# Running sums of a graph layer kept as two interleaved chains per partition instead of one

**Trace summary.** How to read it: one execution, slowest core, us unless ns; L and a number is a source line. 1 busy time by engine, 2 the same in 40 slices (tenths; PEclk the granted TensorE clock), 3 DMA queues, 4 the chain that set the end, 5 groups by cost and what they waited for, 6 DMA issues and landing times. The chain is left out here.

```text
span 8692.5 us, 53360 instructions
## 1 busy us (share of the span) xinstructions
PE 2488.0 (29%) x11750; PEld 2099.4 (24%) x11750; DVE 3744.4 (43%) x7364; ACT 1912.1 (22%) x3038; POOL 5982.9 (69%) x6228
## 2 busy tenths in 40 slices
PE   8553000000050000000014000000002789999964
PEld 6442000000040000000013000000002678888853
DVE  7676656533443333333334333333334512212236
ACT  0111212122242222222224222222221112222222
POOL 0277777777767777777776777777776467777751
PEclk9999999999985555555557555555556789999987
DMA  2355555566676666666666666666667632222249
GB/s 73 109 194 196 207 199 207 199 211 211 211 229 209 207 209 211 211 211 211 209 214 221 209 211 211 211 211 209 207 208 238 192 72 65 65 69 65 64 126 280
DMA packets 586920, 1580.55 MB, mean 182 GB/s; under 512 B 134856, under 2 KB 373780, under 8 KB 548020
## 3 DMA queue, kind: packets, MB, share of 16 engines
q1 hardware_dynamic: 306900, 896.47, 28.0%
q0 software_dynamic: 278608, 668.34, 26.7%
q10 hardware_dynamic: 1296, 14.68, 0.4%
HBM read 819.25 MB, written 759.77 MB: 182 GB/s over the span
## 5 line engine op out<-in xcount | busy, mean ns | idle before, releaser
L890 POOL DMA_INDIRECT acc<-feature_table,staged_indices x4608 | 4416.9, 959 | 1805.8 <-issue 1717.1
L968 DVE SCALAR_TENSOR_TENSOR ps<-ps,keep_within_node,acc 128x256 f32<-128x256 f32 x4689 | 2310.0, 493 | 3280.7 <-DMA acc<-feature_table,staged_indices 2766.7
L845 ACT COPY acc<-ps 128x1024 f32<-128x1024 f32 (+1 forms) x787 | 796.5, 1012 | 3205.5 <-DVE ps L968 3203.4
L1285 POOL DMA_INDIRECT acc<-attention_table,idx x1024 | 992.4, 969 | 336.6 <-issue 336.6
L930 PE MATMUL ps<-work,carry_from_partition 128*128 128x256 f32 x4 | 2.4, 713 | 3941.4 <-ACT work L845 3941.4
L930 PEld LDWEIGHTS ps<-work,carry_from_partition 128*128 128x128 f32 x4 | 1.0, 312 | 3942.2 <-ACT work L845 3942.2
L845 ACT COPY work<-ps 128x1024 f32<-128x1024 f32 (+1 forms) x386 | 390.2, 1011 | 1522.5 <-DVE ps L968 1522.4
L1368 PE MATMUL ps<-work,onehot 128*128 128x256 f32 x3136 | 702.8, 380 | 35.2 <-DMA work<-x_normed_t 35.2
L1358 PE MATMUL ps<-work 128*128 128x256 f32 x3136 | 702.7, 380 | 0.0
L1368 PEld LDWEIGHTS ps<-work,onehot 128*128 128x128 f32 x3136 | 597.5, 191 | 116.3 <-issue 35.3
L1358 PEld LDWEIGHTS ps<-work 128*128 128x128 f32 x3136 | 597.3, 191 | 81.1
(11 more groups left out here) (325 smaller groups left out, 2711.6 us busy)
## 6 DMA issues: line engine op xcount, KB each, us to landing
unning_features_of_edges<-acc SPq DMA_DIRECT2D x195, 2048.0 KB, 7.7
unning_features_of_edges<-work SPq DMA_DIRECT2D x96, 2048.0 KB, 7.8
acc<-feature_table,staged_indices POOLq DMA_INDIRECT x4608, 2.8
expert_rows<-acc SPq DMA_DIRECT2D x196, 256.0 KB, 2.3
onehot<-feature_table SPq DMA_DIRECT2D x147, 256.0 KB, 4.3
acc<-expert_rows SPq DMA_DIRECT2D x25, 1024.0 KB, 8.0
feature_table<-acc SPq DMA_DIRECT2D x98, 256.0 KB, 3.9
work<-expert_rows SPq DMA_DIRECT2D x24, 1024.0 KB, 8.1
```

The costliest lines, as they stand in the source:

```text
L845: nc.scalar.copy(sums_out[slot][:, 4 * j:4 * j + w].rearrange("p c f -> p (c f)"), ps[:, b:b + 2].rearrange("p a f -> p (a f)")[:, 0:w * D ...
L890: nc.gpsimd.indirect_dma_start(out=rows_in[r][:, k], out_offset=None, in_=table, in_offset=bass.IndirectOffsetOnAxis(ap=staged[:, r, k:k + ...
L968: nc.vector.scalar_tensor_tensor(state[k % HELD], state[(k - 1) % HELD if k else before], keep1[:, c + k:c + k + 1], rows_in[r][:, k], ALU ...
L1285: nc.gpsimd.indirect_dma_start(out=rows[:, i % 2, c], out_offset=None, in_=gat_table, in_offset=bass.IndirectOffsetOnAxis(ap=idx[1][:, i * ...
```

**Old kernel.**

- device time, median of 3: 8696.96 us (8690.36 to 8700.1)
- profiled execution: 8694.19 us, span 8692.5 us
- POOL (GpSimd) busy: 5982.9 us (69%)
- DVE (VectorE) busy: 3744.4 us (43%)
- gathers of the layers' loops (L890): 4608, 4416.9 us busy, mean 959 ns, 1805.8 us idle before them
- columns summed in PSUM (L968): 4689, 2310.0 us busy, mean 493 ns, 3280.7 us idle before them
- last VectorE instruction of the preparation (L742): starts at 360.37 us, 0.21 us
- first gather of layer 0: starts at 376.95 us

**Task.**

```python
def _gcn_layer(x, src, dst, norm, W, b, n_nodes):
    h = x @ W
    msg = h[src] * norm[:, None]
    out = jax.ops.segment_sum(msg, dst, num_segments=n_nodes)
    return out + b
...
x = jax.nn.gelu(_gcn_layer(x_piece, src, dst, norm, W1, b1, n_nodes))
x = jax.nn.gelu(_gcn_layer(x, src, dst, norm, W2, b2, n_nodes))
x = _gcn_layer(x, src, dst, norm, W3, b3, n_nodes)
```

**Modification.** Each partition's edges are now two runs of 782 edges (1,564 columns in all instead of 1,563), and the running sums are two chains: columns are gathered and summed in turn, one of the first run, one of the second, so each sum depends on the one two instructions back. The last chunk has 4 columns instead of 3. Stores of a chunk write two stretches of 8 columns for each partition instead of one of 16. Each of the 256 runs has its own carry (four matrix products of 128x128 by 128x256 instead of one) and its own fix row, so two fix gathers and two fix writes replace one of each. The preparation computes these for both runs, and one more block of zero rows is written.

```diff
@@ -15,7 +15,7 @@
 SRC_BITS = 14
 NO_DST = 255
 LAPS = 24
-LAST = (16, 8, 3)
+LAST = (16, 8, 4)
 BIG = -3.0e38
 KEY_BASE = 1 << 30
 EPS = 1e-5
@@ -47,7 +47,8 @@
     RW = HE + 2 * NH
     CH = HE + NH
     E1, E2 = src.shape[0], edges2.shape[1]
-    C1 = -(-E1 // P)
+    H1 = -(-E1 // (2 * P))
+    C1 = 2 * H1
     E1P = P * C1
     REST1 = E1 - (P - 1) * C1
     COLS2 = E2 // P
@@ -61,7 +62,7 @@
     x1_dram = nc.dram_tensor("x_after_gnn", (NB * P, D), F32).ap()
     xnt_dram = nc.dram_tensor("x_normed_t", (NB, P, KD * P), F32).ap()
     key_dram = nc.dram_tensor("sorted_keys", (P * 2048,), I32).ap()
-    sums_dram = nc.dram_tensor("running_features_of_edges", (E1P + 2 * P, D), F32).ap()
+    sums_dram = nc.dram_tensor("running_features_of_edges", (E1P + 3 * P, D), F32).ap()
     first_dram = nc.dram_tensor("target_scores_at_first_edges", (E2 + NB * P, NH), F32).ap()
     run_dram = nc.dram_tensor("running_sums_of_edges", (E2 + P, RW), F32).ap()
     y_dram = nc.dram_tensor("expert_rows", (NB * P, NE, D), F32).ap()
@@ -100,8 +101,8 @@
         part = sb("partition_number", [P, 1])
         idx = [sb("idx1", [P, C1], I32), sb("idx2", [P, COLS2], I32)]
         keep1 = sb("keep_within_node", [P, C1])
-        carry_from = sb("carry_from_partition", [P, P])
-        fix_at = sb("row_of_leading_run", [P, 1], I32)
+        carry_from = sb("carry_from_run_to_run", [P, 2, 2, P])
+        fix_at = sb("rows_of_leading_runs", [P, 2], I32)
         take1 = sb("last_edge_of_gnn_node", [P, NB], I32)
         staged = sb("staged_indices", [P, 4, U], I32)
         unsorted_i = sb("unsorted_flag", [P, 1], I32)
@@ -529,10 +530,11 @@
             follow_i = area(1, I32)
             pi, bits_i = area(1, I32), area(8, I32)
             bits, flips, t2 = area(8), area(8), area(2)
-            down, up, heads = area(P), area(P), area(P)
+            down, up, heads, lower_or_same = area(P), area(P), [area(P), area(P)], area(P)
             cnt, tot, incl, base, begin, has, t, shift = (area(NB) for _ in range(8))
-            one = [area(1) for _ in range(11)]
-            prev, cont, nxt, nof, firstf, last, fixable, tt0, tt1, breaks, whole = one
+            prev, cont, nxt, nof, firstf, last, fixable, tt0, tt1, whole = (area(2) for _ in range(10))
+            breaks = area(1)
+            by_run = lambda v: v.rearrange("p (h c) -> p h c", h=2)
             assert at[0] <= second.dump_at
             spare = onehot[:].rearrange("p a u m -> p (a u m)")
             keys = [spare[:, j * CK:(j + 1) * CK] for j in range(2)]
@@ -652,7 +654,7 @@
                     for c in range(1, CHUNKS):
                         load_x(sp, c)
                     sp.dma_start(acc[0:TAIL, (NB - 1) * D:NB * D], x[(NB - 1) * P:N]).then_inc(s_xc[CHUNKS - 1], 16)
-                    for j in range(2):
+                    for j in range(3):
                         sp.dma_start(sums_dram[E1P + j * P:E1P + (j + 1) * P].rearrange("p (a f) -> p a f", f=P),
                                      zeros[:].unsqueeze(1).broadcast_to([P, D // P, P])).then_inc(s_z, 16)
                     for c in range(CHUNKS):
@@ -662,7 +664,7 @@
                         at = slice(c * PER * P, (c + 1) * PER * P)
                         sp.dma_start(table[at].rearrange("(b p) f -> p b f", p=P),
                                      acc[:, c * PER * D:(c + 1) * PER * D].rearrange("p (b f) -> p b f", f=D)).then_inc(s_tw, 16)
-                    sp.wait_ge(s_z, 32)
+                    sp.wait_ge(s_z, 48)
                     sp.wait_ge(s_tw, 16 * CHUNKS)
 
                 @block.vector
@@ -698,32 +700,45 @@
                     link(nc.vector.memset(up, 0.0))
                     nc.vector.tensor_copy(down[:, 1:P], ident[:, 0:P - 1])
                     nc.vector.tensor_copy(up[:, 0:P - 1], ident[:, 1:P])
+                    nc.vector.tensor_tensor(lower_or_same, lower[:], ident[:], ALU.add)
                     link(nc.vector.tensor_copy(dst_f, dst_i))
-                    nc.vector.tensor_copy(heads, dst_f[:, 0:1].broadcast_to([P, P]))
-                    nc.vector.tensor_copy(begin[:, 0:1], dst_f[:, 0:1])
-                    nc.vector.tensor_copy(begin[:, 1:2], dst_f[:, C - 1:C])
-                    nc.vector.tensor_scalar(last, dst_f[:, C - 1:C], 1.0, None, ALU.add)
-                    nc.vector.memset(keep[:, 0:1], 0.0)
-                    link(nc.vector.tensor_tensor(keep[:, 1:C], dst_f[:, 1:C], dst_f[:, 0:C - 1], ALU.is_equal))
+                    node, kept, number = by_run(dst_f), by_run(keep), by_run(column)
+                    first_node, last_node = begin[:, 0:2], begin[:, 2:4]
+                    for h in range(2):
+                        nc.vector.tensor_copy(heads[h], node[:, h, 0:1].broadcast_to([P, P]))
+                        nc.vector.tensor_copy(first_node[:, h:h + 1], node[:, h, 0:1])
+                        nc.vector.tensor_copy(last_node[:, h:h + 1], node[:, h, H1 - 1:H1])
+                        nc.vector.tensor_scalar(last[:, h:h + 1], node[:, h, H1 - 1:H1], 1.0, None, ALU.add)
+                        nc.vector.memset(kept[:, h, 0:1], 0.0)
+                    link(nc.vector.tensor_tensor(kept[:, :, 1:H1], node[:, :, 1:H1], node[:, :, 0:H1 - 1], ALU.is_equal))
                     dve.sem_inc(s_sh, 1)
-                    link(nc.vector.tensor_reduce(nof, keep[:, 1:C], AX.X, ALU.min))
-                    link(nc.vector.scalar_tensor_tensor(dst_f[:, 1:C], keep[:, 1:C], 2.0 * C, column[:, 1:C],
+                    link(nc.vector.tensor_reduce(nof, kept[:, :, 1:H1], AX.X, ALU.min))
+                    link(nc.vector.scalar_tensor_tensor(node[:, :, 1:H1], kept[:, :, 1:H1], 2.0 * C, number[:, :, 1:H1],
                                                         ALU.mult, ALU.add))
-                    link(nc.vector.tensor_reduce(firstf, dst_f[:, 1:C], AX.X, ALU.min))
-                    nc.vector.tensor_scalar(tt0, firstf, -1.0, float(C - 1), ALU.add, ALU.min)
+                    link(nc.vector.tensor_reduce(firstf, node[:, :, 1:H1], AX.X, ALU.min))
+                    for h in range(2):
+                        nc.vector.tensor_scalar(tt0[:, h:h + 1], firstf[:, h:h + 1], -1.0, float((h + 1) * H1 - 1),
+                                                ALU.add, ALU.min)
                     dve.wait_ge(s_shd, 1)
-                    link(nc.vector.tensor_copy(prev, ps[:, 4, 0:1]))
-                    link(nc.vector.scalar_tensor_tensor(carry_from[:], ps[:, 3, 0:P], begin[:, 1:2], lower[:], ALU.is_equal, ALU.mult))
+                    nc.vector.tensor_copy(prev[:, 1:2], last[:, 0:1])
+                    link(nc.vector.tensor_copy(prev[:, 0:1], ps[:, 4, 0:1]))
+                    for of in range(2):
+                        for to in range(2):
+                            earlier = lower_or_same if (of, to) == (0, 1) else lower[:]
+                            nc.vector.scalar_tensor_tensor(carry_from[:, of, to], ps[:, 3, to * P:(to + 1) * P],
+                                                           last_node[:, of:of + 1], earlier, ALU.is_equal, ALU.mult)
                     link(nc.vector.tensor_scalar(tt1, prev, -1.0, None, ALU.add))
-                    link(nc.vector.tensor_tensor(cont, begin[:, 0:1], tt1, ALU.is_equal))
+                    link(nc.vector.tensor_tensor(cont, first_node, tt1, ALU.is_equal))
                     dve.sem_inc(s_sh, 1)
+                    nc.vector.tensor_copy(nxt[:, 0:1], cont[:, 1:2])
                     dve.wait_ge(s_shd, 2)
-                    link(nc.vector.tensor_copy(nxt, ps[:, 4, 1:2]))
+                    link(nc.vector.tensor_copy(nxt[:, 1:2], ps[:, 4, 1:2]))
                     link(nc.vector.tensor_tensor(whole, nof, nxt, ALU.mult))
                     link(nc.vector.tensor_scalar(whole, whole, -1.0, 1.0, ALU.mult, ALU.add))
                     link(nc.vector.tensor_tensor(fixable, cont, whole, ALU.mult))
-                    link(nc.vector.scalar_tensor_tensor(tt0, part[:], float(C), tt0, ALU.mult, ALU.add))
-                    link(nc.vector.tensor_scalar(tt1, part[:], float(E1P + P), None, ALU.add))
+                    link(nc.vector.scalar_tensor_tensor(tt0, part[:].broadcast_to([P, 2]), float(C), tt0, ALU.mult, ALU.add))
+                    nc.vector.tensor_scalar(tt1[:, 0:1], part[:], float(E1P + P), None, ALU.add)
+                    link(nc.vector.tensor_scalar(tt1[:, 1:2], part[:], float(E1P + 2 * P), None, ALU.add))
                     link(nc.vector.tensor_tensor(tt0, tt0, tt1, ALU.subtract))
                     link(nc.vector.tensor_tensor(tt0, tt0, fixable, ALU.mult))
                     link(nc.vector.tensor_tensor(tt0, tt0, tt1, ALU.add))
@@ -748,10 +763,11 @@
                     nc.tensor.matmul(ps[:, 6, 0:NB], ones[:], cnt, start=True, stop=True)
                     nc.tensor.matmul(ps[:, 6, NB:2 * NB], lower[:], cnt, start=True, stop=True).then_inc(s_pre, 1)
                     pe.wait_ge(s_sh, 1)
-                    nc.tensor.transpose(ps[:, 3, 0:P], heads, ident[:])
```

(92 more changed lines are left out.)

**Effect.** New time over old: 1.0088, so slower.

The changed kernel takes 8769.32 us (median of 8, 8766.49 to 8777.31) against 8692.37 us before (also a median of 8): ratio 1.0088, 95% interval 1.0077 to 1.0099, slower by about 77 us. The forecast was 8708 us. The profiled execution has a span of 8770.9 us against 8692.5 us, 78.4 us more.

The account below looks back on a forecast made before the run. The prediction took GpSimd's gathers, not VectorE, to set the pace in all three layers' loops. About 3.1 us a layer, 9 us for three, plus 1 to 2 us for stores gave +11 us: 8708 us, range 8692 to 8728 us.

Parts of the forecast that it names:

- a faster VectorE can only save time off the path: Loops of the three layers: GpSimd sets the pace, so two chains shorten only VectorE's part, almost all off the path.
- its sum of 11 us: Whole kernel: about 9 us at three layer ends plus 1 to 2 us for stores, +11 us or 0.13%.
- denser work on VectorE slowing GpSimd: Gathers of all layers: 10 ns more on each of 4692 gives about 8755 us; chance 0.18 for slower overall.
- 46 us: Layer 0's 1536 loop gathers: their extra 30 ns each, 975 against 945 ns, hold 46 us in all.
- Layer ends: End of each layer: extra gather net 0 to +0.5 us, fix +2.8 us; about 3.1 us a layer, 9 us for three.
- the stores: Stores of running sums: different store stretches and the wider last store cost +1 to +2 us in all.
- The extra gathers, less what the shorter sums gave back: Each layer's end: one more gather costs 1.25 us, shorter sums return about that; net 0 to +0.5 us.
- Preparation: Before the first gather: some 3 us extra VectorE work is hidden, its last instruction ending 16 us earlier.

**Why the prediction was wrong.**

**Measured cause.** The change made the kernel 77 us slower (8769.3 against 8692.4 us), and 64.6 us of it is in the gathers of layer 0, which VectorE holds up for longer. GpSimd issues 1,564 gathers there, one behind the other, and their rate is the layer's time; whatever lengthens a gather lengthens the kernel. While VectorE works on two SBUF operands (the sorting work that runs between the sums in layer 0 only) a gather that comes up is held until that operation, or in some cases the next one, ends. Time so held (what the gathers take beyond 0.946 us each) was 59.4 us before and 124.0 us after, nearly all of it (54.0 and 118.9 us) with two kinds of such operations, bf16 comparisons and the min and max of the sort. The two chains bring this about: with only the dependency waits of the sums put back in layer 0, the changed kernel took 8705.5 us with 58.8 us held, and with only the sums' spacing changed in the kernel before (each sum takes up the running sum of two instructions back and waits only for that, so its results leave out every second edge, with the same amount of work) it took 8766.3 us with 125.5 us held.

**That a faster VectorE can only save time off the path: wrong, and this is the step that failed.** The forecast read from layer 1 that VectorE has time to spare (606 of 1000 us idle before the sums) and from that took two chains to touch nothing but VectorE's part; its sum of 11 us has no term for the gathers of layer 0. The idle time was real, and in layers 1 and 2 the effect is indeed zero (945 ns a gather, before and after). But in layer 0 the two engines are tied by more than semaphores. The 64 pairs of bf16 comparisons of the sorting work held gathers for 25.9 us before and 72.9 us after, with 64 gathers held in both kernels: not more gathers, but longer, 1.14 us each instead of 0.41. In the old kernel each was let go when the first comparison of the pair ended; in the new one 47 gathers that came up during the first stayed held to the end of the second. The sort's min and max operations, two in a row as well, held gathers for 28.1 us before and 46.0 us after, and for 27.3 us in the run with the waits back. There no gather was held past the operation during which it came up; with the sums' new spacing more of them came up during the max (73 instead of 56), and earlier in it, so that each was held 0.40 us instead of 0.15. So 47.0 us of the rise are with the comparisons, about 42 of them by late release (47 gathers, 0.89 us from the end of the first to the end of the second), and 17.9 us are a matter of where the sort's operations fall against the gathers.

The Trainium skill ("SBUF — State Buffer", section "🔬 SBUF: two separate sides") describes the shared port pair of VectorE and GpSimd as an exclusive lock, and a DMA issued from GpSimd as starved of descriptors while VectorE has the pair. Its section "Who interferes with whom" adds that a VectorE instruction with two SBUF inputs contends with GpSimd instructions that read SBUF, and one with at most one SBUF input, outside the two-port modes, does not. The trace agrees on both: the comparisons, with two SBUF inputs, hold gathers, and layers 1 and 2, whose sums read one SBUF tensor and PSUM, leave every gather at 945 ns. That section of the Trainium skill also tells of a probe in which `tensor_tensor` did not stall a DMA; here the comparisons are `tensor_tensor` and held gathers for 72.9 us, and the measurement decides. By the Trainium skill's section on the two sides the wait ends with VectorE's instruction; here 47 gathers that came up during the first comparison waited through the next one too, up to 1.98 us, and there too the measurement decides.

**Why a held gather stays held into the second comparison: only partly known.** The first explanation, that the pairs merely fall elsewhere against the gathers, failed: with one more sum before each pair in the changed kernel, some gathers came up 0.98 to 1.00 us after the first comparison's start, where the old kernel had 0.96 to 0.99, and were held to the end of the second all the same; the kernel took 8778.9 us. With a wait on that extra sum every one of the 64 held gathers was let go at the end of the first, and the time fell to 8730.5 us (one run; the kernel before took 8702.6 us beside it). VectorE ran the same 7,444 instructions in both, so its load isn't the reason either. What the runs show is that a pause of VectorE among the sums since the last pair (a wait on a predecessor, or a wait for rows) goes with early release, and an unbroken row of operations with late release, with 4 exceptions in 448 gathers of eight kernels. Why a pause that lies before the pair matters for the boundary inside it was not found.

**A rival that the forecast named, denser work on VectorE slowing GpSimd, was the right one, with the wrong size and place.** It quoted layer 0's 975 ns against 945, and put a hypothetical 10 ns on every gather of three layers, 8755 us, with 0.18 for slower in all. The rise is 41 ns on each of layer 0's 1,564 gathers (64.6 us) and nothing in layers 1 and 2. The trace of before held what was needed to take it more seriously: layer 0's gathers were already held for 59 us, each to the end of a VectorE operation, where the forecast counted 46 us, and a change of VectorE's rhythm there could not be taken as neutral.

**Layer ends: right in kind, low by a few us.** The forecast put the second fix gather, the second fix write, the wider addition and the extra gather at 3.1 us a layer, 9 us in all, and the stores at 1 to 2 us. The ends grew by 3.0, 3.4 and 4.4 us, and the extra gathers add 1.25 us each. Over the three layers, from the fix gather to the first node gather it took 8.4 us more, as forecast. From the last store to the fix gather it took 3.9 us more, against 1 to 2 us for the stores, and this term was too small. The extra gathers, less what the shorter sums gave back, made 2.2 us, against 0 to 1.5 us. In layer 1 the shorter sums did give back most of one (the last store was issued 5.87 us after the last gather instead of 6.95); VectorE had been busy there for 3.3 us after the last rows landed, and not 2 as the forecast read. With the held time taken away, 78.4 - 64.6 = 13.8 us remain, against the 11 us forecast; with the waits back the changed kernel is 10 us slower than before, and that is what the rest of the change costs with the old spacing.

**Preparation: right.** The forecast had its extra work on VectorE hidden, and the first gather starts at 376.93 us against 376.95.

**What to carry to other kernels.**

When GpSimd issues DMAs one behind the other and sets the pace, look at the spread of their durations, not at their mean, and at which VectorE operation ends 0.8 us before the long ones end: idle time of VectorE says nothing about how its SBUF-only operations hold GpSimd. A change that only makes an off-path engine faster may still change this, so price it in the stage where the two meet (here layer 0), not in the clean one. Two such operations back to back can cost a held gather both of them; here they did where VectorE ran without a pause. A wait of about a tenth of a microsecond, on an engine with time to spare, gave back 62 us between the two comparisons (8769.3 to 8707.3 us), where it moved the pairs so that hardly a gather was held by them, and 48 us before them (8778.9 to 8730.5 us, in the kernel with the extra sum).

**What the runs showed of the hardware.**

- A gather held by a VectorE operation ends 0.82 us after that operation; undisturbed it takes 0.946 us. For the comparisons the difference was 0.813 to 0.832 us in all kernels.
- Take 0.126 us after its start as the moment at which a gather needs what VectorE holds. Gathers that came to it up to 0.096 us after the start of the first comparison of a pair were not held; from 0.118 us on they were.
- Gathers that came up at the same moment (0.98 us after the start of the first of two comparisons) were held for 0.24 us in the kernel before, whose sums leave VectorE a pause of 0.036 us each, and for 1.11 us in the changed kernel with one more sum before each pair, where VectorE ran without a pause.
- With the min and max pairs of the sort, in both kernels, no gather was held past the operation during which it came up; VectorE pauses 0.04 us behind each max.
- Stores of running sums in two 8 KB stretches for each partition instead of one of 16 KB took 8.2 us instead of 7.7 from issue to landing (medians), and the hardware queue's packets rose from 306,900 to 345,188 for the same data.
